# Attention core loop: fp32 scores on four 32-row strips, V products of four groups, reordered lists

**Profiler page.** The page is one execution under the profiler, slowest core; times in us unless marked ns, Lnnn a source line. Parts: engine busy times, 40 slices in busy tenths (PEclk is TensorE's granted clock), DMA queues, the critical chain, the costliest instruction groups (busy, mean ns, idle before and its releaser), DMA issues. The chain is left out here.

```text
span 1364.2 us, 20530 instructions
## 1 busy us (share of the span) xinstructions
PE 1224.7 (90%) x6747; PEld 958.3 (70%) x6747; DVE 856.4 (63%) x1862; ACT 584.5 (43%) x1837; POOL 478.5 (35%) x535
## 2 busy tenths in 40 slices
PE   2289999999937999999999999958999998799998
PEld 2268888888824777777777777744666765688887
DVE  5777776777436777777777777646456412544442
ACT  6464344433127776767776776612222211000000
POOL 0555444544212323232332222318556410222220
PEclk8579999999978999999999999977999975799999
DMA  7112222222471211111211111115100000011111
GB/s 239 46 62 81 97 101 101 81 97 101 114 155 44 67 40 39 49 40 38 63 40 38 41 48 31 34 13 153 44 19 22 24 31 16 32 47 46 46 46 47
DMA packets 76657, 84.26 MB, mean 62 GB/s; under 512 B 26498, under 2 KB 53636, under 8 KB 76468
## 3 DMA queue, kind: packets, MB, share of 16 engines
q1 hardware_dynamic: 76596, 83.49, 19.9%
HBM read 54.11 MB, written 29.36 MB: 61 GB/s over the span
## 5 line engine op out<-in xcount | busy, mean ns | idle before, releaser
L704 POOL TENSOR_TENSOR pr<-pr,rsum 128x512 f32<-128x512 f32 x128 | 133.2, 1040 | 312.3 <-DVE rsum L737 312.3
L1062 ACT ACTIVATE pr<-ps,mx 128x128 f32<-128x128 f32 x512 | 181.1, 377 | 12.0 <-DVE mx L732 12.0
L458 PE MATMUL ps<-whi,xhi 128*128 128x512 f32 x384 | 152.2, 396 | 0.6 <-DVE xlo L281 0.6
L460 PE MATMUL ps<-whi,xlo 128*128 128x512 f32 x384 | 150.7, 392 | 0.0
L459 PE MATMUL ps<-wlo,xhi 128*128 128x512 f32 x384 | 150.6, 392 | 0.0
L730 DVE TENSOR_TENSOR ps<-ps,mask 128x512 f32<-128x512 f32 x128 | 89.4, 699 | 86.8 <-PE ps L895 86.3
L1056 ACT ACTIVATE pT<-ps 128x512 f32<-128x512 f32 x128 | 77.2, 603 | 124.3 <-PE ps L902 123.6
L201 POOL TENSOR_TENSOR qkv<-qkv,rp 128x512 f32<-128x512 f32 (+1 forms) x48 | 65.8, 1371 | 160.6 <-DVE rp L304 159.8
L1062 ACT ACTIVATION_READ_ACCUMULATOR pr<-ps,mx 128x1 f32 x512 | 111.8, 218 | 0.0
L928 PE MATMUL ps<-wohi,ohi 128*128 128x512 f32 x256 | 101.6, 397 | 2.8 <-DVE uplo L756 1.6
L1731 PE MATMUL ps<-weffhi,xhi 128*128 128x512 f32 x256 | 102.4, 400 | 1.4 <-DVE xlo L1677 1.4
(11 more groups left out here) (280 smaller groups left out, 2762.6 us busy)
## 6 DMA issues: line engine op xcount, KB each, us to landing
qkv_out<-qkv SPq DMA_DIRECT2D x48, 256.0 KB, 2.0
s4d_out<-ST SPq DMA_DIRECT2D x16, 512.0 KB, 3.2
x<-s4d_out SPq DMA_DIRECT2D x16, 512.0 KB, 3.3
q<-qkv_out SPq DMA_DIRECT2D x32, 256.0 KB, 2.5
h<-s4d_out SPq DMA_DIRECT2D x16, 512.0 KB, 4.0
out<-o SPq DMA_DIRECT2D x16, 512.0 KB, 2.6
wraw<-in_L_attn_Wq SPq DMA_DIRECT2D x1, 4096.0 KB, 18.6
woraw<-in_L_attn_Wo SPq DMA_DIRECT2D x8, 512.0 KB, 12.4
```

The lines of the kernel that those rows point to most:

```text
L458: M(out, xhi[:, k, :], whi[:, k, n], start=(k == 0), stop=False)
L460: last = M(out, xlo[:, k, :], whi[:, k, n], start=False, stop=(k == KC - 1))
L704: G.tensor_tensor(tile, tile, rsum[:, (s - 1) % 2, :].unsqueeze(2).to_broadcast([P, 4, T]), ALU.mult).then_inc(s_pn, 1)
L1062: last = A(pr[:, g % 2, j, :], ps[:, B_S + g % 2, j * T:(j + 1) * T], ACT.Exp, bias=mx[:, g % 2, j:j + 1], scale=-1.0, accum_out=rsum[:, g ...
```

**Old kernel.**

| what | before |
|---|---|
| median of three runs | 1367.84 us |
| the profiled execution | 1366.02 us |
| its span in the profile | 1364.2 us |
| mean granted TensorE clock | 0.931 |
| TensorE (PE) busy | 1224.7 us, 90% of the span |
| VectorE (DVE) busy | 856.4 us, 63% |
| ScalarE (ACT) busy | 584.5 us, 43% |
| GpSimd (POOL) busy | 478.5 us, 35% |
| last score matmul of each group (L895) | 128, from 413.6 to 876.4 us |

**Reference program.**

```python
q = (resid @ Wq)...   # 32 heads of 32; k, v: 8 heads, each shared by 4 q heads; q and k rotated
att = jnp.einsum('bhgqd,bhkd->bhgqk', qg, k) / math.sqrt(D_HEAD)
att = jnp.where(causal, att, -jnp.inf)
probs = jax.nn.softmax(att, axis=-1)
out = jnp.einsum('bhgqk,bhkd->bhgqd', probs, v) @ Wo
...
logits = x @ route_w.T                      # one of 8 experts by its largest logit
wh = (one_hot(argmax) * max)[..., None] * (x @ A)
out = einsum(wh, Bw)                        # rank 16
```

**Patch.** The operands of the scores are plain fp32 now: q and k are transposed and evicted once, with no low parts and no zero blocks. The scores of four groups are made at once, by sixteen matmuls with 32 rows and 128 columns each, four on four row strips of the array, into four PSUM banks. The product with V takes four groups at once, four matmuls of 512 columns instead of sixteen of 128 in two parts. The output products of a sequence go half by half of the columns into one PSUM bank, and their share of each step changes (`AT`); the lists of all engines are put in another order, with the banks divided anew.

```diff
-        qhi = sb("qhi", [P, 2, 4, T], F32R); qlo = sb("qlo", [P, 2, 4, T], F32R)
-        khi = sb("khi", [P, 2, 4, T], F32R); klo = sb("klo", [P, 2, 4, T], F32R)
+        qT = sb("qT", [P, 2, 4, T]); kT = sb("kT", [P, 2, T])
         ohi = sb("ohi", [P, L], F32R); olo = sb("olo", [P, L], F32R)
         mask = sb("mask", [P, T]); whT = sb("whT", [P, T], F32R); whlo = sb("whlo", [P, T], F32R); wh = sb("wh", [P, E, R])
+        pT = sb("pT", [P, 4, 4, T]); sb("spare", [P, 768])
...
-        B_S, B_PT, B_PV, B_O, B_X = 0, 2, 3, 4, 6
+        B_S, B_PT, B_PV, B_O, B_X = 0, 4, 5, 6, 7
...
-        UNITS = [(half, 4 * part + kk) for part in range(2) for half in range(2) for kk in range(4)]
-        AT = [0, 3, 5, 7, 8, 10, 12, 14, 16]
+        UNITS = [(half, kc) for half in range(2) for kc in range(KC)]
+        AT = [0, 2, 3, 4, 4, 5, 8, 12, 16]
...
                 def maxima(i, g):
-                    dve.wait_ge(s_sc, i * NG + g + 1)
-                    tile = ps[:, B_S + g % 2, :].rearrange("p (h k) -> p h k", k=T)
+                    dve.wait_ge(s_sc, 2 * i + g // 4 + 1)
+                    tile = ps[:, B_S + g % 4, :].rearrange("p (h k) -> p h k", k=T)
                     V.tensor_tensor(tile, tile, mask[:, :].unsqueeze(1).to_broadcast([P, 4, T]), ALU.subtract).then_inc(s_msk, 1)
...
-                def low_q(i, j, bank):
-                    dve.wait_ge(s_qe, 2 * i + j + 1)
-                    V.tensor_tensor(qlo[:, j, :, :].rearrange("p g t -> p (g t)"), ps[:, B_X + bank, :],
-                                    qhi[:, j, :, :].rearrange("p g t -> p (g t)").bitcast(F32), ALU.subtract).then_inc(s_ql, 1)
-
-                def low_k(i, j, bank):
-                    dve.wait_ge(s_ke, 2 * i + j + 1)
-                    for jj in range(4):
-                        rows = slice(32 * jj, 32 * jj + 32)
-                        last = V.scalar_tensor_tensor(klo[rows, j, jj, :], ps[rows, B_X + bank, P:2 * P], -SCALE, khi[rows, j, jj, :].bitcast(F32),
-                                                      ALU.mult, ALU.subtract)
-                    last.then_inc(s_kl, 1)
...
-                def transpose_q(i, j, bank):
+                def transpose_q(i, j):
                     pe.wait_ge(d_qk[j], 32 * i + 32)
                     for gi in range(4):
-                        last = nc.tensor.transpose(ps[:, B_X + bank, gi * P:(gi + 1) * P], q[:, j, gi * P:(gi + 1) * P], ident[:, :])
+                        last = nc.tensor.transpose(ps[:, B_PV, gi * P:(gi + 1) * P], q[:, j, gi * P:(gi + 1) * P], ident[:, :])
                     last.then_inc(s_tq, 1)
 
-                def transpose_k(i, j, bank):
-                    nc.tensor.transpose(ps[:, B_X + bank, P:2 * P], k[:, j, :], ident[:, :]).then_inc(s_tk, 1)
-
-                def scores(i, g):
-                    if g % 4 == 0:
-                        pe.wait_ge(s_ql, 2 * i + g // 4 + 1)
-                        pe.wait_ge(s_kl, 2 * i + g // 4 + 1)
-                    wait(pe, s_exp, i, NG, g - 1)
-                    out = ps[:, B_S + g % 2, :]
-                    qh, ql = qhi[:, g // 4, g % 4, :], qlo[:, g // 4, g % 4, :]
-                    kh, kl = (a[:, g // 4, :, :].rearrange("p j t -> p (j t)") for a in (khi, klo))
-                    M(out, qh, kh, start=True, stop=False)
-                    M(out, qh, kl, start=False, stop=False)
-                    M(out, ql, kh, start=False, stop=True).then_inc(s_sc, 1)
+                def transpose_k(i):
+                    pe.wait_ge(d_qk[1], 32 * i + 32)
+                    pe.wait_ge(s_qe, 2 * i + 1)
+                    for j in range(2):
+                        last = nc.tensor.transpose(ps[:, B_PV, j * P:(j + 1) * P], k[:, j, :], ident[:, :])
+                    last.then_inc(s_tk, 1)
+
+                def scores(i, h):
+
+                    pe.wait_ge(s_ke, i + 1)
+                    pe.wait_ge(s_qe, 2 * i + h + 1)
+                    wait(pe, s_exp, i, NG, 4 * h)
+                    for gi in range(4):
+                        for jj in range(4):
+                            rows = slice(32 * jj, 32 * jj + 32)
+                            last = M(ps[:, B_S + jj, gi * T:(gi + 1) * T], qT[rows, h, gi, :], kT[rows, h, :], start=True, stop=True)
+                    last.then_inc(s_sc, 1)
 
                 def probsT(i, s):
                     n = i * NG + s - 2
...
                         last = nc.tensor.transpose(ps[:, B_PT, j * T:(j + 1) * T], pr[:, s % 2, j, :], ident[:, :])
                     last.then_inc(s_pt, 1)
 
-                def values(i, s):
-                    half = (s // 4 + 1) % 2
-                    if s % 4 == 0:
-                        pe.wait_ge(d_v[half], 16 * i + (16 if s else 0))
-                        wait(pe, s_olo, i, 2, 0 if s else -1)
+                def values(i, s, core, ahead):
+
+                    half = 0 if s == 6 else 1
+                    pe.wait_ge(d_v[half], 16 * i + (0 if half else 16))
+                    if half and core:
+                        pe.wait_ge(s_qe, 2 * i + 2)
+                    elif half:
+                        pe.wait_ge(s_olo, 2 * i - 1)
+                    elif ahead:
+                        pe.wait_ge(s_ke, i + 2)
+                    else:
+                        pe.wait_ge(s_olo, 2 * i)
                     pe.wait_ge(s_pte, NG * i + s - 2)
-                    for n in range(s - 4, s - 2):
-                        cols = slice((n % 4) * T, (n % 4 + 1) * T)
-                        for jj in range(4):
-                            rows = slice(32 * jj, 32 * jj + 32)
-                            last = M(ps[rows, B_PV, cols], vk[:, half, rows], pT[:, n % 4, jj, :], start=True, stop=True)
+                    for jj in range(4):
+                        rows = slice(32 * jj, 32 * jj + 32)
+                        last = M(ps[rows, B_PV, :], vk[:, half, rows], pT[:, jj, :, :].rearrange("p j t -> p (j t)"), start=True, stop=True)
                     last.then_inc(s_pv, 1)
 
                 def output(i, units):
                     for u in units:
                         half, kc = UNITS[u]
                         if kc == 0:
-                            wait(pe, s_res, i, 2, half - 3)
+                            wait(pe, s_res, i, 2, half - 2)
                         if half == 0 and kc in (0, 4):
                             pe.wait_ge(s_olo, 2 * i - 1 + kc // 4)
                         if u == 0 and isinstance(i, int) and i == 1:
                             pe.wait_ge(s_upl, KC)
-                        out, n, o = ps[:, B_O + half, :], slice(half * 512, half * 512 + 512), slice(kc * T, (kc + 1) * T)
+                        out, n, o = ps[:, B_O, :], slice(half * 512, half * 512 + 512), slice(kc * T, (kc + 1) * T)
                         M(out, ohi[:, o], wohi[:, kc, n], start=(kc == 0), stop=False)
                         M(out, ohi[:, o], wolo[:, kc, n], start=False, stop=False)
                         last = M(out, olo[:, o], wohi[:, kc, n], start=False, stop=(kc == KC - 1))
-                        if u == 7:
+                        if u == 11:
                             last.then_inc(s_wa, 1)
                         if kc == KC - 1:
                             last.then_inc(s_wo, 1)
 
-                def transpose_xn(i, core):
-                    pe.wait_ge(s_xn, i - 1)
-                    if core:
-                        pe.wait_ge(s_ql, 2 * i + 2)
-                        pe.wait_ge(s_kl, 2 * i + 2)
+                def transpose_xn(i, half):
+                    if half == 0:
+                        pe.wait_ge(s_xn, i - 1)
+                        wait(pe, s_out, i, 2, -4)
                     else:
-                        pe.wait_ge(s_out, 2 * i - 4)
-                    for half in range(2):
-                        for kc in range(4):
-                            last = nc.tensor.transpose(ps[:, B_X + half, kc * P:(kc + 1) * P], xn[:, (4 * half + kc) * P:(4 * half + kc + 1) * P], ident[:, :])
-                        last.then_inc(s_tn, 1)
+                        pe.wait_ge(s_tne, 2 * i - 3)
+                    for kc in range(4):
+                        last = nc.tensor.transpose(ps[:, B_X, kc * P:(kc + 1) * P], xn[:, (4 * half + kc) * P:(4 * half + kc + 1) * P], ident[:, :])
+                    last.then_inc(s_tn, 1)
 
                 def routes(i):
                     pe.wait_ge(s_tne, 2 * i - 2)
...
                     pe.wait_ge(s_wh, i - 1)
                     nc.tensor.transpose(ps[:, B_X, 0:P], wh[:, :, :].rearrange("p e r -> p (e r)"), ident[:, :]).then_inc(s_wht, 1)
 
-                def update(i, ahead):
-                    pe.wait_ge(s_whl, i - 1)
-                    for half in range(2):
-                        if ahead:
-                            pe.wait_ge((s_ql, s_kl)[half], 2 * i + 3)
-                        out, n = ps[:, B_X + 1 - half, :], slice(half * 512, half * 512 + 512)
-                        M(out, whT[:, :], up[:, n], start=True, stop=False)
```

(214 more changed lines are left out.)

1 line of the change is left out of this document (removed).

**Estimate beforehand.** The prediction took TensorE to bound the loop: about 4 us a sequence saved, at most 65 us, of which exposed waits leave half, 2 us times 16, 33 us. It forecast 1335 us, range 1302 to 1362.

**Outcome.** Run time went up by 5.2%.

The changed kernel took 1441.49 us (median of four runs, 1434.66 to 1445.78); the kernel before took 1370.05 in the same comparison. The ratio is 1.0515, with a 95% interval of 1.0464 to 1.0566: slower by some 71 us, where 35 us less were forecast. The profiled execution took 1441.47 us, its span is 1439.7.

The account below looks back on a forecast made before the run.

Parts of the forecast that it names:

- the wait: Second half's scores wait for the first half's last exponential; TensorE dry twice a sequence, one to two microseconds each.
- TensorE sets the pace: Loop over sixteen sequences, some 463 us: TensorE busy 97.51 of 100 us, so work removed is gain until another limit.
- Row strips overlap: Scores: sixteen matmuls per half sequence take about 0.9 us, at most 1.3; scores fall from 5.5 to about 1.8 us.
- The strongest rival named there: Scores: strips don't overlap, sixteen matmuls take some 3.5 us against 2.8; about 1397 us; slower given 0.12.
- TensorE is relieved of 4 us a sequence: Loop: cheaper scores plus some 0.5 us from the wide product with V; at most 65 us in all.
- the prediction's 29.5 us: Loop before the change: time of one sequence of eight groups, from 27 softmax groups in the steady stretch.
- TensorE runs dry twice a sequence: Loop, early in the sequence above all: exposed softmax links leave about 27.5 us a sequence, half of the ceiling.

**Why the prediction was wrong.**

The main cause: the new order of TensorE's list puts the transposes of the layer norm, which now share one PSUM bank, ahead of the softmax's transposes, so the whole list stands still behind them, and TensorE's granted clock falls to half around these waits. A sequence came to take 33.5 us in place of 29.15; TensorE stands still for 6.05 us of it, where 0.6 stood before. Moving only these transposes behind the softmax's in their step brought 51 of the 71 us back (1390.4 us against 1441.5); with the update's last addition also moved behind the first maximum 65 came back (1376.5 us, against some 1370 for the kernel before).

The step of the prediction that failed is the wait: it set two waits of one to two microseconds a sequence, for the exponentials, against 4 us of work saved. The runs showed three, 6.05 us in all, 4.8 of them for the layer norm, and a second cost that the prediction put at nothing, the halved clock.

Waits and clock, taken apart by filling the idle time with matmuls that add zero:

| | not filled | filled |
|---|---|---|
| order of the lists as changed | 1441.5 us | 1404.5 us |
| layer norm's transposes and last addition later | 1376.5 us | 1366.8 us |

With the clock held up by filling (0.97 in the mean from 410 to 860 us in both kernels), the order is worth 37.7 us (1404.5 less 1366.8): that is waits. Filling is worth 37.0 us in the changed order: that is clock. In the better order filling brings only 9.7 us more. The two causes are not independent; the waits bring the low clock, and shortening them takes most of both.

Point by point:

- *TensorE sets the pace, so work taken from it is a gain.* Right before (97.51 us busy of 100), wrong after (81.72). In the first half of a sequence the order of the links became the limit, as TensorE's list waits for the layer norm there.
- *Row strips overlap, so sixteen score matmuls take 0.9 us.* Nearly right: 1.17 us at full clock, so 2.3 us a sequence where 5.5 stood, against 1.8 forecast. The strongest rival named there, strips that don't overlap, is wrong: with the second half's scores made in two pairs of groups, eight matmuls on two strips took 1.16 us, as long as sixteen on four. The Trainium skill, page "TensorEngine Tiling (Array Packing)", section "Key Properties", says that different tiles can load weights and multiply in parallel; the trace agrees with its 1.17 us for sixteen on four strips.
- *TensorE is relieved of 4 us a sequence.* Too much. At full clock, with the lists reordered and filled, score batches follow each other every 29.3 us a sequence (608.28 to 637.62), of which it is busy 28.45 us. The eleven filling matmuls take 2.5 us of that by the distance of their starts (0.23 us each) and 3.3 by their busy time in the trace, so 25.1 to 25.9 us of work are left. Before it was 28.4 (97.51% of 29.15; the prediction's 29.5 us, from 27 groups in 100 us, is a little long). So 2.5 to 3.3 us a sequence, some 40 to 53 us in all and not 65.
- *TensorE runs dry twice a sequence for one to two microseconds, for the exponentials of the half before.* Mis-sized and misplaced: three waits, 3.0, 1.8 and 1.2 us, 6.05 a sequence. The wait for the exponentials is the shortest. Making the second half's scores in two pairs took that one away and brought 11.7 us in the reordered kernel; in the changed order the same edit made the kernel 31 us slower, with a mean clock of 0.81 between 410 and 860 us in place of 0.87. The two longer waits are for the layer norm, whose links the prediction did not follow through the lists, though the diff shows them at the head of TensorE's third and fourth steps and their banks cut from two to one.
- *What the prediction left out: the clock.* It took every duration at a granted clock of 1.00, as the kernel before had it. In one sequence of its trace, from 611.93 to 620 us, the changed kernel runs at half clock for most of 8 us, just where scores (2.09 us instead of 1.17) and routing (2.89 instead of 2.12) hold up the second half. The Trainium skill, page "TensorE: Matmul & The Clock Gate", section "What's actually happening", tells that the throttled state is the default and that activity releases it; the trace agrees, with 0.56 and 0.59 behind the idle stretches and 1.00 when they are filled.

What stays open: the later addition on VectorE was only run on top of the moved transposes, not by itself; the two transposes were only moved together; and what sharing one bank costs, apart from the order, no run separates. The runs do not show why the clock falls at once in some sequences and later in others. Even reordered and filled, the kernel only equals the one before (0.9986 to it), and reordered with the scores in pairs it is 0.3% faster (0.9972): the work saved on TensorE is mostly idle time or filling in the first half, where four of sixteen output products stand in place of eight. That this distribution is the remaining limit was not tested.

**What to carry to other kernels.**

Before counting work taken from a full engine as gained, walk its new list and ask of every entry which bank or tile it waits for and who stands behind it: a link of a side chain at the head of an in-order list stops the main chain too. When a change opens waits on TensorE, price the work behind them at half clock as well; adding zero matmuls there is a cheap way to tell how much of a loss is clock. An edit that removes one wait can only be judged once the larger waits ahead of it have gone.

**What the runs showed of the hardware.**

- More TensorE work made a kernel 37 us faster: twenty matmuls a sequence with a zero operand took the granted clock from 0.90 to 1.00 between 560 and 660 us.
- Sixteen fp32 matmuls of 32 rows and 128 columns on four row strips took 1.17 us from first start to last end at full clock and 2.09 at half; eight of them on two strips took as long, 1.16 and 2.08. The product with V, four matmuls of 512 columns on four column strips, took 1.06.
- The clock fell at different points of like waits. In one sequence of the changed kernel TensorE stood still from 604.10 to 607.13 and from 610.07 to 611.93 us, with work between; the granted clock was 1.00 up to the end of the second wait and 0.50 from 612.40. With the second half's scores made in pairs it was 0.50 from 579.5 us, half a microsecond before a first wait of 3.03 us ended.
- Shorter waits were enough as well: with the layer norm's transposes moved behind the softmax's, TensorE waited 1.90 us, worked 1.07, waited 0.88, and ran at 0.50 behind that.
